# A fifth ring place for the edge stream, and one W1 product to a unit in a two-layer graph kernel

### What does this kernel compute?

```python
# first layer
e_sum = segment_sum(edge_attr, dst, 6250)           # edge_attr: 206250 x 128 float32
e_agg = e_sum / maximum(cnt, 1.0)[:, None]
h = relu(concat([x, e_agg, u[batch]], axis=1) @ W1 + b1)      # W1: 384 x 256
x = layernorm(x + (h @ W2 + b2))
# second layer
agg = segment_sum(x[src], dst, 6250)
h = relu(bn(((1 + eps) * x + agg) @ W1b + b1b))
x = layernorm(x + bn(h @ W2b + b2b) + x)
```

### What was edited?

The ring gets a fifth place, which lies in zn from column 1024 on; its first load waits until the targets that lie there have been used (rel_made). Unit u now uses place u mod 5 and its load waits for the products of unit u - 5. The four products of a block with W1 (hidden) and their relus, so far two each in the units 7 and 8 behind the block, now come one each in the units 7 to 10. The steps behind them move: outs from units 10 and 11 to 11 and 12, the residual from 11 to 12, the seventh block's turn_rows and copy_turned from 9 to 10.

```diff
+SPARE = 1024
+DEEP = RING + 1
+        spare = scratch[:, SPARE:SPARE + UG * EPP * D].rearrange("p (h j f) -> p h j f", h=UG, j=EPP)
-        edges_in = [sem(f"edges_in{k}") for k in range(RING)]
+        edges_in = [sem(f"edges_in{k}") for k in range(DEEP)]
+        def unit_rows(u):
+            return spare if u % DEEP == RING else edges[:, u % DEEP, :, :, :]
             def load(u):
-                if u >= RING:
-                    sp.wait_ge(seg_mm, u - RING + 1)
+                rows_of = unit_rows(u)
+                if u == RING:
+                    sp.wait_ge(rel_made, 1)
+                if u >= DEEP:
+                    sp.wait_ge(seg_mm, u - DEEP + 1)
...
-                        sp.dma_start(edges[:, u % RING, h, :, :],
+                        sp.dma_start(rows_of[:, h, :, :],
...
 # ScalarE
-                for k in range(2):
-                    b = behind(u, 7 + k)
+                for i in range(4):
+                    b = behind(u, 7 + i)
                     if b is not None:
-                        relu(L0, b, 2 * k)
-                        relu(L0, b, 2 * k + 1)
-                b = behind(u, 9)
+                        relu(L0, b, i)
+                b = behind(u, 10)
                 if b == NBLK - 2:
                     copy_turned(L0, b + 1)
 # VectorE
-                b = behind(u, 11)
+                b = behind(u, 12)
                 if b is not None:
                     add_residual(L0, b)
 # TensorE
-                pe.wait_ge(edges_in[u % RING], (u // RING + 1) * 16 * UG)
+                pe.wait_ge(edges_in[u % DEEP], (u // DEEP + 1) * 16 * UG)
...
-                                         edges[:, u % RING, h, j, :], start=(j == 0), stop=(j == EPP - 1))
+                                         unit_rows(u)[:, h, j, :], start=(j == 0), stop=(j == EPP - 1))
...
-                for k in range(2):
-                    b = behind(u, 7 + k)
+                for i in range(4):
+                    b = behind(u, 7 + i)
                     if b is not None:
-                        if k == 0:
+                        if i == 0:
                             pe.wait_ge(L0["start_ready"], b + 1)
-                        hidden(L0, b, 2 * k)
-                        hidden(L0, b, 2 * k + 1)
-                b = behind(u, 9)
+                        hidden(L0, b, i)
+                b = behind(u, 10)
                 if b == NBLK - 2:
                     turn_rows(L0, b + 1)
-                b = behind(u, 10)
+                b = behind(u, 11)
                 if b is not None:
                     if b == NBLK - 2:
                         pe.wait_ge(L0["xT_ready"], NBLK)
                     outs(L0, b, 0, 4)
-                b = behind(u, 11)
+                b = behind(u, 12)
                 if b is not None:
                     outs(L0, b, 4, BT)
```

More of the change, by code:

```diff
@@ L425, in load @@
                     for h in range(UG):
-                        sp.dma_start(edges[:, u % RING, h, :, :],
+                        sp.dma_start(rows_of[:, h, :, :],
                                      attr[first + h * GROUP:first + (h + 1) * GROUP, :].rearrange("(p j) f -> p j f", j=EPP)
-                                     ).then_inc(edges_in[u % RING], 16)
+                                     ).then_inc(edges_in[u % DEEP], 16)
                 else:
                     for h in range(2):
-                        sp.dma_start(edges[:, u % RING, h, :, :],
+                        sp.dma_start(rows_of[:, h, :, :],
                                      attr[first + h * GROUP:first + (h + 1) * GROUP, :].rearrange("(p j) f -> p j f", j=EPP)
-                                     ).then_inc(edges_in[u % RING], 16)
+                                     ).then_inc(edges_in[u % DEEP], 16)
                     for h in range(2, UG):
-                        sp.dma_start(edges[:, u % RING, h, :, :], last_edges).then_inc(edges_in[u % RING], 16)
+                        sp.dma_start(rows_of[:, h, :, :], last_edges).then_inc(edges_in[u % DEEP], 16)
             for u in range(RING):
```

### What does the profiler show before the change?

One profiled execution on the slowest core, in us unless ns is written; L12 is line 12 of the kernel. 1 busy time (PEld: TensorE's weight loads), 2 busy tenths in 40 slices (PEclk: granted clock), 3 DMA queues, 4 the chain that ended last, 5 costly groups with the idle time before them and its releaser, 6 DMA issues.

```text
span 764.4 us, 24927 instructions
## 1 busy us (share of the span) xinstructions
PE 678.8 (89%) x10379; PEld 571.8 (75%) x10379; DVE 520.3 (68%) x825; ACT 481.4 (63%) x705; POOL 99.0 (13%) x90
## 2 busy tenths in 40 slices
PE   1788998989899898983999999999999999999971
PEld 1566777777767676672889999999999999999751
DVE  5464454353525354389798999999999999995364
ACT  1423436354533635465888888888888888887384
POOL 7220202213130401231000000000000000003300
PEclk9977999999989999996999999999999999999996
DMA  8999999999999999600000000000000000000023
GB/s 288 332 372 359 370 339 386 371 382 357 365 353 310 384 354 385 236 6 8 2 3 0 0 0 0 0 0 0 0 0 0 0 0 0 0 0 2 1 74 98
DMA packets 70490, 117.26 MB, mean 153 GB/s; under 512 B 8707, under 2 KB 15965, under 8 KB 70401
## 3 DMA queue, kind: packets, MB, share of 16 engines
q1 hardware_dynamic: 68849, 114.65, 42.3%
q0 software_dynamic: 1568, 1.61, 0.7%
HBM read 113.03 MB, written 4.03 MB: 153 GB/s over the span
## 4 chain that ended last, share of the span: by engine, by line
PE 75%; DMA 7%; DVE 7%; ACT 4%; issue 3%; SPq 2%; DVEq 0%; ACTq 0%
PE psC L372 35%; PE psB L1266 11%; PE psB L345 11%; DMA ring<-in_edge_attr 7%; PE psB L1321 3%; PE psC L1281 3%; PE psC L1341 3%; PE psB L1326 2%; PE psB L1269 2%; SPq L426 2%; PE psC L1282 2%; ACT zn L803 2%; DVE zn L877 1%; DVE ring L311 1%; DVE stats L982 1%
## 5 line engine op out<-in xcount | busy, mean ns | idle before, releaser
L372 PE MATMUL psC<-acc 128*128 128x256 f16 x2401 | 293.3, 274 | 0.0
L372 PEld LDWEIGHTS psC<-acc 128*128 128x128 f16 x2401 | 226.2, 98 | 29.4
L311 DVE TENSOR_TENSOR ring<-zn,lo_iota 128x8192 bf16<-128x8192 bf16 x49 | 216.5, 4419 | 0.0
L357 ACT ACTIVATE acc<-psB 128x784 int32<-128x784 f32 x196 | 154.7, 816 | 43.9 <-PE psB L345 43.9
L333 ACT ACTIVATE index<-index,row_scale 128x1568 bf16<-128x1568 bf16 x98 | 156.4, 1598 | 16.7 <-DVE index L320 16.4
L660 ACT ACTIVATE onehot<-hot 128x512 f32<-128x512 bf16 x101 | 68.0, 674 | 135.2 <-DVE hot L903 135.2
L1266 PE MATMUL psB<-ring,onehot 128*32 128x128 f32 x3232 | 118.2, 289 | 26.0 <-issue 16.4
L916 DVE TENSOR_TENSOR acc<-acc,psC 128x140 f32 x101 | 30.4, 301 | 160.0 <-PE psC L1282 155.7
L1266 PEld LDWEIGHTS psB<-ring,onehot 128*32 128x32 f32 x3232 | 89.1, 115 | 47.0 <-issue 33.0
L345 PE MATMUL psB<-index,ring 128*128 128x49 bf16 x3136 | 107.6, 187 | 13.8 <-ACT index L333 13.1
L345 PEld LDWEIGHTS psB<-index,ring 128*128 128x128 bf16 x3136 | 103.3, 97 | 19.4 <-issue 13.2
(11 more groups left out here) (174 smaller groups left out, 618.5 us busy)
## 6 DMA issues: line engine op xcount, KB each, us to landing
ring<-in_edge_attr SPq DMA_DIRECT2D x404, 256.0 KB
out_rows<-zn SPq DMA_DIRECT2D x6, 448.0 KB
src_pad<-in_src SPq DMA_DIRECT2D x1, 805.5 KB
sources<-src_pad,start_i POOLq DMA_INDIRECT x49
zn<-in_dst SPq DMA_DIRECT2D x1, 768.0 KB
w1a_s<-in_L_gnn_W SPq DMA_DIRECT2D x1, 384.0 KB, 3.4
out_rows<-zn SPq DMA_DIRECT2D x1, 384.0 KB
w2a_s<-in_L_gnn_W SPq DMA_DIRECT2D x1, 128.0 KB, 3.3
```

The costliest lines, as they stand in the source:

```text
L311: nc.vector.tensor_tensor(out=lo_hot[:, 1 - tb, :, :, :], in0=tile_of(slot, t)[:, 0:PAIRS].rearrange("p (g q) -> p g q", q=Q).unsqueeze(2) ...
L357: nc.scalar.activation(count_words[:, tb, :, GP * g:GP * (g + 1)].rearrange("p h (a k) -> p h a k", a=2), psB[g % 2][:, :, 0:8 * TILES].re ...
L372: last = nc.tensor.matmul(psC[tb][:, 0:2 * D], counts16[:, tb, h, :], x16[:, h, :, :].rearrange("p a f -> p (a f)"), start=(h == 0), stop= ...
```

### What were the times without the change?

| what | value |
|---|---|
| time, median of 3 runs | 770.64 us (768.85 to 773.24) |
| profiled execution: its own time, span | 766.28 us, 764.4 us |
| granted TensorE clock, mean | 0.964 |
| TensorE matmuls busy | 678.8 us, 89% |
| VectorE busy | 520.3 us, 68% |
| ScalarE busy | 481.4 us, 63% |
| last edge load issued | 313.9 us |
| last edge matmul begins | 327.2 us |
| moved up to 330 us | 113.55 MB, mean 344 GB/s |

### What was predicted before the run?

The prediction took the edge stream and TensorE, almost level, to bound the edge stage. It expected 2 us at the start plus 6 us over 73 units, less about 1 us at the last block: net about 7 us, 763.6 us (757 to 769.5).

### Did it help?

Change in run time: +3.1%.

| | before | changed |
|---|---|---|
| time, median | 769.97 us | 794.09 us |
| lowest, highest | 768.85, 773.24 us | 789.83, 796.55 us |
| profiled execution: its time, span | 766.28, 764.4 us | 793.42, 791.6 us |
| granted TensorE clock, mean | 0.964 | 0.944 |
| unit 0 to unit 15 | 44.2 us | 47.4 us |

The changed kernel is slower by 24.1 us: the ratio is 1.0307, with a 95% interval of 1.027 to 1.0344. Three executions that took 1,656 to 1,659 us, two of the kernel before and the profiled one of the kernel with both moves, are left out of the medians. Of the 27.2 us between the two spans, 23.3 lie in the 73 units from 15 to 88, in which most of the first layer's block work is done.

The account below looks back on a forecast made before the run.

Parts of the forecast that it names:

- the edge stream and TensorE are almost level: Edge stage, first 327 us: a unit takes 2.99 us, against 2.70 us for the stream with a full queue.
- the next bound: Edge stage: TensorE, busy some nine tenths of it, limits the gain to about a quarter of the gap to 2.70 us.
- One unit with one product takes 3.3 us instead of 4.80: Units behind a block: 3.06 us of W1 products spread over twice as many units, 3.3 us each; no work removed.
- 2 us come back at the start: Start of the edge stream: about half of the 5 us stretch at half rate is won back, 2 us.
- The 73 units go from 2.99 to 2.91 us each: Edge stage, first to sixth block: each unit gets 0.08 us shorter, 6 us in all.
- The way to the slower side: Another half-clock stretch from denser TensorE, and last block's outputs running into the tail: 775 us; slower by over 0.5%, chance 0.07.
- the 1 us: End of the edge stage: about 1 us lost where TensorE works off the last block after the stream has ended.

### Why was the prediction wrong?

**The main cause.** The change made the kernel slower by 24.1 us (794.09 against 769.97 us) because the new dealing-out of the first layer's work makes VectorE late with the one-hot matrices that TensorE's products need. VectorE makes the matrix of unit u + 2 at the start of its own unit u, in program order with all its other work, so a unit in which it is held up makes the next matrix late. Two such places arose, one in unit 8 (a wait for gathered indices, 3.74 us in the block looked at) and one in unit 12 (two steps together, 2.63 us) behind each block; TensorE stood still for 2.27 and 2.36 us behind them. With the new dealing-out alone, on four places, the kernel took 796.91 us; with the fifth place alone it took 768.49 us. With the split of the gathered sources one unit later it took 782.79 us, with the row statistics one unit later 781.94 us, and with both 773.52 us. In the 73 units that hold 23.3 us of the loss, TensorE was idle for 16.1 us more and busy for 7.2 us more.

**That the edge stream and TensorE are almost level, and TensorE's own work "the next bound": this is the step that failed.** The forecast weighed only those two, and took it that units of even length let the ring run more smoothly, for 6 us over 73 units. It did not follow the other engines through the same units, and put nothing on what the moved steps do to VectorE.

- The gathers: GpSimd's seven gathers are issued 1.25 us apart and land some 6 us after the last one, so that 14.6 us pass from the cast of the start positions in unit 4 to their first use in unit 8. Before, VectorE got there after 14.1 us and waited 0.5 us in the block looked at. Two units of 4.80 us covered the gathers; as two of 3.3 us they did not. After the change VectorE got there after 11.1 us and waited, 18.6 us in all over six blocks where it was 0.7. TensorE's wait ahead of the products went from 0.33 to 2.27 us there, and the ninth unit from 3.76 to 7.58 us; as ScalarE's copy comes late there, two W1 products now fall into it, where it held the first products with W2.
- The residual moved from unit 11 to unit 12, where the row statistics stand: 1.15 and 1.45 us, now without a one-hot matrix made between them. TensorE waited 2.36 us for the next one, and the thirteenth unit went from 1.52 to 4.37 us. In the kernel before, with nothing moved but the statistics into the unit of the residual, the time was 776.99 us, against 770.24 us without that move.

The rows for both stood in the trace of the kernel before: its timeline has the cast, the gathers and VectorE's first use of them, which had already come to wait 0.5 us and so had nothing to spare. The Trainium skill, on the page "PSUM — Partial Sum Buffer", section "Engine vs sequencer instructions", says that the queues of ScalarE, VectorE and GpSimd are strictly first in, first out. The trace agrees: the one-hot matrix behind the waiting split began only after it, at 200.89 us, though by the kernel's text nothing it needed was missing.

**"One unit with one product takes 3.3 us instead of 4.80": right.** It took 3.30 and 3.29 us. But the 3 us that the two units gave up in each block were what hid the gathers.

**"2 us come back at the start": not seen.** The stretch from 30 to 35 us moved 200 GB/s after 189, and with the fifth place alone unit 15 came at 74.92 us after 74.11. The forecast had it that the fifth load waits there for the first unit's matmuls. But SyncE's queue had other loads to issue first, the last of them of src_pad, until 29.28 us before and 30.16 us after. The edge loads went on at 29.89 us before and at 30.20 us after, so leaving out the wait could win 0.6 us at most. SyncE's queue before:

```profile
28.75 0.53 SPq L464 DMA_DIRECT2D src_pad<-in_src  x1
29.89 12.63 SPq L426 DMA_DIRECT2D ring<-in_edge_attr  x20
```

**"The 73 units go from 2.99 to 2.91 us each": mis-sized, as it rested on the ring.** By ScalarE's copies they were at 2.93 us before. The fifth place alone made 2.91 of it, 1.9 us in all, and its total is within its interval of no gain (0.9937 to 1.0003). The loads waited 77.1 us for TensorE before and 76.8 us with five places: a place more doesn't let the stream run ahead for long where TensorE, nine tenths busy, frees the places. With the new dealing-out a unit took 3.25 us, on four places or five.

**The way to the slower side was named, but with the smaller cause.** It was to be a stretch of half clock, with the last block's outputs running into the tail, for 775 us.

- The clock had a share. The first 15 units had a mean granted clock of 0.64 where it was 0.81, and took 3.2 us longer. With the new dealing-out alone they took 6.6 us longer than before, and the 32 products of a unit 1.94 us where 1.08 us go with the full clock; the 73 units behind them then took 237.5 us, as in the changed kernel (237.4). In the 73 units the changed kernel's mean granted clock was 0.95 where it was 0.98, and TensorE's 7.2 us of longer busy time fit that. In the third block it was 0.50 from 205 to 207 us, shortly behind the first pause, which ended at 202.11 us, and the first sixteen matmuls with W2 took 3.5 us instead of 1.8. That the pauses bring the clock down was not tried by itself.
- But the loss is there without it. In the second block, at a granted clock of 1.00 in both kernels, the units 7 to 13 took 27.21 us instead of 23.50, with TensorE busy for 22.7 and 22.5 us.
- The tail cost nothing: from unit 88 to the second layer's sums it took 71.7 us, 0.2 us more than before. Nor is the 1 us seen that was taken off for the last block.

That two steps of other engines would meet in one unit, or that shorter units uncover a latency, was not weighed at all; less than a tenth was put on slower.

**What stays open:** the last 3 us or so, between both moves at once and the kernel before. Each block's work then still falls differently on units 9 to 13, but which part of it costs was not measured. Open too is how much of the loss would stay if the clock held in every block.

### What carries over to other kernels?

In a software pipeline dealt out by steps, a step's length is also the cover of every latency that spans it: before work is evened out, measure for each producer and consumer on the other engines how much time lies between them, and how much the latency needs (here 14.6 us needed, 14.1 at hand, 11.1 after). When one step is moved, look on every in-order engine at what it now shares its step with, and compare the sum with how far that engine runs ahead of the one it feeds. More buffer places help only as far as the consumer leaves them free: read first how long the loads wait for it.

### What did the runs show of the hardware?

- The gathers, of 32 KB each (128 rows of 64 words), took GpSimd 1.25 us from one to the next, and a median of 5.7 us (4.4 to 6.9) from issue to landing beside an edge stream that keeps the DMA engines busy. The Trainium skill, page "DMA: Bandwidth & Descriptors", section "Anatomy of one DMA — SWDGE (gpsimd) path", has a fit of about 2.0 us plus the bytes over 436 GB/s; as an estimate by that page this is 2.1 us. The trace has 5.7 us beside the stream, and this decides here. That the gathers are slower because of the stream was not tried by itself.
- A fifth megabyte in flight did not make the gathers later: 14.64 us before and 14.86 us after, in the block looked at.
- Two levels of the granted clock show in the products: 32 of them took 1.08 us where the window row has 1.00, and 1.93 to 1.94 us where it has 0.50. In the profile with the new dealing-out alone the row has 1.00 from 40 to 80 us, and the products take 1.94 us: a row of the clock is worth checking against the length of a known matmul.
- VectorE was 66% busy over the span and still set the pace in two units of each block. Its share of the time gave no hint of it; the releaser in brackets behind ScalarE's one-hot copy (6.55 us, VectorE's line 912) did.
